# Layer 3's attention: GpSimd adds the halves of its products before VectorE sums them

## What was changed

After each of its products in the half sweeps, GpSimd waits for that product and adds elements 8 to 15 of the last axis to elements 0 to 7, in place; VectorE's sum over that tile reads 8 elements instead of 16. The semaphore for GpSimd's products counts two per tile.

```diff
-        s0_max, prod_pool = sig_then("s0_max", 8, "prod_pool", 16)
+        s0_max, prod_pool = sig_then("s0_max", 8, "prod_pool", 32)
...
                 product3(nc.gpsimd, prod3_pool[h % 2], 2 + k, q % 2, phase, t).then_inc(prod_pool.sem, 1)
+                pool.wait_ge(*prod_pool(q, 2 * h + 1))
+                near, far = prod3_pool[h % 2][:, :, :, 0:8], prod3_pool[h % 2][:, :, :, 8:16]
+                nc.gpsimd.tensor_tensor(near, near, far, ALU.add).then_inc(prod_pool.sem, 1)
...
-            act.wait_ge(*prod_pool(LP, 16))
+            act.wait_ge(*prod_pool(LP, 32))
...
             def sum_of_pool(q, h):
-                dve.wait_ge(*prod_pool(q, h + 1))
-                sum3(q, h, prod3_pool[h % 2], 2 + h % 2).then_inc(sum_pool.sem, 1)
+                dve.wait_ge(*prod_pool(q, 2 * h + 2))
+                sum3(q, h, prod3_pool[h % 2][:, :, :, 0:8], 2 + h % 2).then_inc(sum_pool.sem, 1)
```

## The program it belongs to

```python
q = (h @ Wq + bq).reshape(b, t, H, HD)                 # H = HD = 16
kv = ((h @ Wdown + bdown) @ Wup + bup).reshape(b, t, H, 2 * HD)
k, v = jnp.split(kv, 2, axis=-1)
att = jnp.einsum('bthd,btgd->bthg', q, k) / np.sqrt(HD)
att = jax.nn.softmax(att, axis=-1)
out = jnp.einsum('bthg,btgd->bthd', att, v).reshape(b, t, D)
x = x + (out @ Wo + bo)
```

## Where the time went without the edit

| | before |
|---|---|
| median of 3 runs | 1468.28 us (1466.4 to 1468.59) |
| profiled execution, its time | 1466.42 us |
| its span | 1464.6 us |
| TensorE busy | 1298.6 us (89%) |
| VectorE busy | 1017.6 us (69%) |
| GpSimd busy | 630.6 us (43%) |
| ScalarE busy | 565.8 us (39%) |
| chain of waits, share of VectorE / GpSimd | 23% / 6% |
| layer 3's attention, first to last half sweep | about 954 to 1355 us |

### One profiled run, no edit

One profiled execution on the slowest core, in us unless ns is written; L12 is line 12 of the kernel. 1 busy time (PEld: TensorE's weight loads), 2 busy tenths in 40 slices (PEclk: granted clock), 3 DMA queues, 4 the chain that ended last, 5 costly groups with the idle time before them and its releaser, 6 DMA issues.

```text
span 1464.6 us, 18666 instructions
## 1 busy us (share of the span) xinstructions
PE 1298.6 (89%) x6536; PEld 1101.9 (75%) x6536; DVE 1017.6 (69%) x1854; ACT 565.8 (39%) x952; POOL 630.6 (43%) x339
## 2 busy tenths in 40 slices
PE   5999999999994799938888999998899989997798
PEld 4989687889683699827776788876777777875686
DVE  7499678499774555548766433489739994799987
ACT  3300423300521688715445454433443344432331
POOL 4321104811006567576003462376346452655690
PEclk9899899899897899959999999999899999997799
DMA  5401001400007689853001647313212161232000
GB/s 187 147 26 30 29 15 58 145 30 15 0 1 251 216 270 312 269 179 89 1 0 43 221 167 253 129 65 130 108 63 103 62 226 65 74 121 101 0 1 29
DMA packets 45886, 154.96 MB, mean 106 GB/s; under 512 B 6993, under 2 KB 7777, under 8 KB 45665
## 3 DMA queue, kind: packets, MB, share of 16 engines
q1 hardware_dynamic: 38848, 136.08, 27.4%
q0 software_dynamic: 4608, 12.59, 2.6%
q10 hardware_dynamic: 2336, 5.11, 1.0%
HBM read 120.98 MB, written 32.77 MB: 105 GB/s over the span
## 4 chain that ended last, share of the span: by engine, by line
PE 56%; DVE 23%; issue 8%; POOL 6%; ACT 4%; DMA 2%; SPq 0%; DVEq 0%; ACTq 0%; POOLq 0%
PE bank L443 17%; PE bank L447 16%; PE bank L446 16%; DVE G L496 3%; DVE bank L2424 3%; DVE F L2448 2%; POOL xs L685 2%; DVE acc L2448 2%; PE bank L891 1%; POOL VW L496 1%; PE bank L1212 1%; POOL w_lo L677 1%; DVE acc L2717 1%; PE bank L1040 1%; POOL VW L690 1%
## 5 line engine op out<-in xcount | busy, mean ns | idle before, releaser
L443 PE MATMUL bank<-x_hi,w_hi 128*128 128x512 f32 (+1 forms) x560 | 218.0, 389 | 29.5 <-POOL w_lo L723 7.9
L446 PE MATMUL bank<-x_lo,w_hi 128*128 128x512 f32 (+1 forms) x560 | 211.7, 378 | 0.0
L447 PE MATMUL bank<-x_hi,w_lo 128*128 128x512 f32 (+1 forms) x560 | 211.4, 378 | 0.0
L723 POOL TENSOR_TENSOR w_lo<-raw,w_hi 128x1024 fp32r<-128x1024 f32 x36 | 89.2, 2478 | 194.9 <-ACT w_hi L1693 180.0
L443 PE MATMUL bank<-hid_hi,w_hi 128*128 128x512 f32 x328 | 133.2, 406 | 20.4 <-DVE hid_lo L2379 15.9
L443 PEld LDWEIGHTS bank<-x_hi,w_hi 128*128 128x128 f32 x560 | 109.4, 195 | 54.4 <-issue 18.3
L1794 ACT ACTIVATE hid_hi<-bank 128x512 fp32r<-128x512 f32 x96 | 57.5, 598 | 216.1 <-DVE bank L2424 216.1
L446 PE MATMUL bank<-hid_lo,w_hi 128*128 128x512 f32 x328 | 130.5, 398 | 0.0
L447 PE MATMUL bank<-hid_hi,w_lo 128*128 128x512 f32 x328 | 130.5, 398 | 0.0
L447 PEld LDWEIGHTS bank<-x_hi,w_lo 128*128 128x128 f32 x560 | 109.2, 195 | 19.2
L446 PEld LDWEIGHTS bank<-x_lo,w_hi 128*128 128x128 f32 x560 | 109.8, 196 | 17.5
(11 more groups left out here) (467 smaller groups left out, 3545.4 us busy)
## 6 DMA issues: line engine op xcount, KB each, us to landing
raw<-in_skill SPq DMA_DIRECT2D x32, 768.0 KB, 4.3
raw<-in_l1e SPq DMA_DIRECT2D x20, 513.0 KB, 5.3
base<-xs SPq DMA_DIRECT2D x38, 256.0 KB, 4.3
ys<-F SPq DMA_DIRECT2D x38, 256.0 KB, 4.9
VW<-in_l1e SPq DMA_DIRECT2D x18, 513.0 KB, 5.2
w_hi<-kept SPq DMA_DIRECT2D x12, 768.0 KB, 4.3
w_lo<-kept SPq DMA_DIRECT2D x12, 768.0 KB, 5.9
raw<-in_l0c SPq DMA_DIRECT2D x12, 512.0 KB, 3.6
```

The lines of the kernel that those rows point to most:

```text
L443: i = nc.tensor.matmul(out, sh, mh, start=first, stop=False)
L446: nc.tensor.matmul(out, sh, ml, start=False, stop=False)
L447: return nc.tensor.matmul(out, sl, mh, start=False, stop=last)
L723: nc.gpsimd.tensor_tensor(lo[:, UP3], src[:, UP3], hi[:, UP3].bitcast(F32), ALU.subtract).then_inc(w_up_ready.sem, 1)
```

## On the chip

New time over old: 1.0075, so slower.

The changed kernel takes 1477.38 us (median of 10 runs, 1472.92 to 1484.28), the kernel before 1467.55 us (10 runs, 1462.10 to 1469.69): a ratio of 1.0075, 95% interval 1.0054 to 1.0096, so some 10 us slower.

A forecast was written before the change was run, and what follows sets the result against it. Turns between GpSimd and VectorE's products were taken to bound the first scores, VectorE the values before the change, TensorE nearly the later scores. 1468.3 + 10 + 5 = 1483 us, less a little for the tail: 1481 us, range 1470 to 1492.

The forecast's parts named there:

- the main mechanism: Layer 3's attention: a VectorE product and a GpSimd tensor_tensor do not overlap but take turns, whole instructions at a time.
- The first stretch: Scores of the first attention batch: turns already full at 10.63 us per two steps; two adds lengthen each pair 2.6 us, +10 us.
- The values with their tail: Values of three batches, +4 to +7 us, entered as 5, then a little less for the tail: 1483 to 1481 us.
- the longer step: Values of three batches: VectorE's product waits for GpSimd's product and add, +0.3 us over 4.58 us in 24 steps.
- the tail: End of the forecast sum: a little less time there, taking 1483 us to 1481 us.
- The shorter sum: VectorE's 48 halved sums of GpSimd's tiles, 1.21 us each before: about 0.6 us shed per step, 29 us in all.
- the other side: VectorE-bound values and tail steps: VectorE's product gets in ahead of the add, 0.4 us in some 24 steps, about 1459 us; faster 0.10.
- The scores of the later batches: Scores beside the experts' matmuls: TensorE nearly full, 1.1 us shed per pair met by a wait for one add: 0.
- the forecast's case for a gain: Values and tail steps: the add first waits for GpSimd's own semaphore, letting VectorE's product in; about 1459 us, faster 0.10.

## Looking back

### Why the prediction was right, and where it was not

The forecast was 1481 us, range 1470 to 1492, slower with a chance of 0.83. Measured: 1477.38 us, 1.0075 times before. The direction, the range and the main mechanism held; the terms of the sum were off. The first stretch was put at +10 us and gave +7.8. The values with their tail were put at +5 - 2 = +3 us; they gave +5.1 us in the first trace of the changed kernel and +1.9 in a second, and no difference clear of noise in a kernel with the adds there alone. That this part came out near +3 us is luck in part: the longer step forecast for all three batches came in some of their steps only, and the tail, forecast to give a little, cost. (The shorter sum was put at 0.6 us less each, 29 us in all, and was 0.54 us less, 26 us; the time forecast did not hang on it.)

**The main cause.** VectorE's product (two inputs in SBUF) and GpSimd's instructions that read SBUF take turns, whole instructions at a time. In the eight scores steps of the first attention batch (batch 0) the turns were already full before but for 0.2 us: a pair of steps took 10.6 us, and shortening VectorE's sums without any add left it at 10.3. GpSimd's two adds of 1.28 us per pair lengthened it to 12.8 us, and the stretch from 42.6 to 50.4 us, +7.8 us, with GpSimd never idle, VectorE waiting 11.3 us for GpSimd's tiles instead of 2.8 and TensorE 10.6 us for weights made late instead of 5.7. With the adds and short sums in these eight steps alone the kernel took 1478.25 us (1.0074 times before); with them in the 24 values steps alone 1465.95 us (1.0002, interval 0.9979 to 1.0024). The eight steps thus account for 7.8 of the 10 us by the traces, and for all of it by the timed runs, whose intervals reach 3 to 4 us to either side.

**The turns, read from one VectorE product that took 1.63 instead of 1.2 us and ended 1.1 us after GpSimd's products.** Right. In the changed kernel the same arithmetic closes to 0.1 us: GpSimd's work of 10.9 us per pair plus two waits of 1.0 and 0.85 us for VectorE's products is 12.8. A copy with one input in place of the add takes turns as well (1.92 us instead of 1.04), and VectorE's products with one input in PSUM do not (1.21 us beside a running GpSimd product). The Trainium skill, SBUF — State Buffer, section "SBUF: two separate sides", states the rule: VectorE and GpSimd have a port pair in common, and of a VectorE operation with two SBUF inputs and a GpSimd operation that reads SBUF, whichever starts first has it for its whole instruction while the other waits. These three observations agree with it (10.9 + 1.85 against 12.8 us, 1.92 against 1.04, 1.21 unchanged).

**The first stretch, forecast at +10 us from 2.6 us for each of four pairs.** The right mechanism, mis-sized: a pair grew by 2.2 us. I added both adds in full; but before, GpSimd had 1.3 us idle per pair in which one of VectorE's turns ran, and I had taken VectorE's two turns at 1.1 us each into the chain, while after they hold GpSimd up for only 1.85 us together. Four pairs less the last, which is shorter (11.9 us, since its second add waits for nothing), give +7.8.

**The values, forecast at 4.9 to 5.0 us a step in all three batches, +4 to +7 us.** This step failed where VectorE's next product was already waiting when GpSimd's product ended. That was so in batch 0, which kept its step of 4.58 us, and in the last four steps of batch 2, which took 4.5 us. The product then ran ahead of the add. That is the way in which I had named the other side; but it brought no gain, since product, VectorE's turn and add fill the 4.58 us by themselves. In batch 1 a step was 5.03 us, as forecast: there the first step is longer by experts' work of VectorE, and afterwards its product came just after the add had started (why the rhythm settles so was argued from this, not tried). The size is not shown to be +5 us. The three stretches of softmax and values grew by 0.9, 2.0 and 2.2 us in the first trace, but by -0.6, +0.4 and +2.1 in a second trace of the same kernel; the 2.0 was measured at a granted clock of 0.94 and the 0.4 at 1.00, as before. And the kernel with adds and short sums in the values alone was 0.3 us slower by its ratio, 3.5 us at the upper end of its interval.

**"A little less for the tail".** Wrong in sign. In batch 2, whose values end in the tail where TensorE waits, the stretch grew by 2.1 to 2.2 us in each of the three traces with adds and short sums there, and by nothing with the adds in the first stretch alone. Half of it is in the steps of the tail, which took 3.6 to 4.8 us before and were held at 4.5 us by the turns of product, VectorE and add. The other half is at the very end: GpSimd's last product must be followed by an add, on which the last sum waited 1.87 us.

**The scores of the later batches, forecast at 0.** Right: 58.3 and 58.2 us before, 58.3 and 58.4 after. And it is a balance, not an absence: with the adds and full sums these stretches grew by 1.9 and 2.7 us (the second at a granted clock of 0.94 instead of 0.97), and with the short sums they did not grow.

**Where the saving went.** Short sums without adds are worth 13.5 us (1454.45 against 1467.95 us of the kernel before, measured beside it), adds without short sums cost some 24 us (1489.68 against 1465.62 us, likewise). Together they cost 10. The savings lie mostly in the values (-4.7 us in batch 0), where the turn of the add takes them back, and the cost lies in the first scores, where there was hardly a saving to set against it (-1.6 us).

### What to carry to other kernels

Before moving work from VectorE to GpSimd, read from a timeline whether VectorE's two-input instructions in SBUF last longer wherever GpSimd is active; if so, add up both engines' instructions of that kind over one period, and where the sum is already the period (here 10.4 of 10.6 us) anything given to GpSimd is paid for almost in full (here 2.2 of 2.5 us), whatever VectorE sheds. A VectorE operation with an operand in PSUM (1.21 to 1.23 us beside a running GpSimd product), or a reduction (1.19 to 1.22 us), is outside that sum. And price a change stretch by stretch: here 8 of 48 adds made 7.8 of some 10 us.

### What the runs showed that was not expected

A VectorE product that comes while GpSimd is at work waits for one GpSimd instruction and never for two. In the trace of after, 34 of its 48 two-input products in these steps started while a GpSimd instruction ran, and every one ended 1.07 to 1.09 us after that instruction did (1.19 for two that came in its last 0.03 us). The semaphore wait between GpSimd's product and its add, which leaves a gap of some 0.08 us, looks like the door through which VectorE slips in, and the forecast's case for a gain took it so. It is not needed. In 17 of the 34 cases that gap follows; in 8 the next GpSimd instruction is recorded right behind, even 0.03 to 0.06 us before the end of the one ahead, and VectorE still came first. In one of these VectorE's product, started at 981.15 us, ran between GpSimd's two instructions for the low halves of the weights (lines 723 and 726), and the second took 2.28 instead of 1.29 us. What decides is whether VectorE's product is on hand when GpSimd's instruction ends. With VectorE there a step was 4.58 us; with VectorE 0.17 us too late, after the add's start, it was 5.03 us. Batch 0 kept its 4.6 us for five steps in a row in all four traces with adds there, with short sums or full ones.

TensorE's granted clock moves stretches that no change touches by more than most of the terms above: the stretches without attention products took 39.0 to 40.1 us at 1.00 and 41.1 to 41.6 us at 0.96. Where the adds made TensorE wait, in the scores of batch 0, the granted clock fell too, from 1.00 to 0.90; the windows of the two traces:

```profile
956.75:999.34 42.59, 36.86 (x160) 29.42 (x158) 38.65 (x39) 15.60 (x26) 37.36 (x17) 1.00 0.17 56
```

```profile
953.71:1004.08 50.37, 39.77 (x153) 31.52 (x152) 35.60 (x37) 16.13 (x27) 49.74 (x24) 0.90 0.14 47
```

The columns are the stretch, its length, busy time of PE, PEld, DVE, ACT and POOL, the granted clock, the DMA share and GB/s. POOL is busy 49.7 of 50.4 us and the step is as long at a granted clock of 0.86, 0.90 or 0.93 (three traces, 50.4 us each), so the lower clock did not set the length of this stretch. The share at 1.2 GHz came with TensorE waiting more in these traces, but with short sums and no adds the clock was 0.96 there though TensorE waited less for the low halves of the weights (3.1 us against 5.7 before), so what brought it about is open.
